# Gated MLP: the second pair's token shift moved from DMAs to TensorE, VectorE and GpSimd

## The edit

For the second pair, TensorE multiplies the upper features by a 128x256 constant `shifter`. It is zero but for an identity in columns 1 to 128, so that its first 128 columns move a row down by one and its last 128 move row 127 to row 0. The result lands in a bank of the output ring; VectorE copies it from there to h, GpSimd copies the lower features. SyncE has no program in the block any more. The first pair's shift stays with the DMAs. The constant is made at the kernel's start by a memset and a copy on VectorE.

```diff
     def measure_shifted(self, dve, seq):
-        u = seq.parity
-        wait_apart(self.nc, dve, self.c, self.shift.done[u], self.shift.total(seq), 2)
+        if seq.first:
+            wait_apart(self.nc, dve, self.c, self.shift.done, Shift.DMAS * 16, 2)
         self.moments(dve, "", seq, self.shifted(seq))
...
+                                    (c["shifter"][:, 1:P + 1], c["ident"][:, :]),
...
+                def keep_lower(ahead):
+
+                    if ahead.number >= 2:
+
+                        pool.wait_ge(vec.sem, vec.done("xn", ahead.before().before()))
+                    nc.gpsimd.tensor_copy(shift.h[ahead.parity][:, :, lower_half], quad(ahead, z)[:, :, lower_half])\
+                        .then_inc(kept, 1)
+
                 nc.gpsimd.memset(hidden[:, 2, :], 1.0).then_inc(setup, 1)
 
                 def step(ahead, front, back, done):
+                    if ahead and not ahead.first:
+                        keep_lower(ahead)
                     if front and not front.first:
                         entry.rsqrt(pool, "", front)
...
-            @block.sync
-            def _(sp):
-                def step(ahead, front, back, done):
-                    if ahead and not ahead.first:
-                        if ahead.number >= 2:
-
-                            sp.wait_ge(vec.sem, vec.done("xn", ahead.before().before()))
-                        shift.start(sp, z, ahead)
-
-                pipeline(sp, n_pairs, step, 4)
...
+                def copy_upper(ahead):
+
+                    dve.wait_ge(shifted_in, ahead.number)
+                    nc.vector.tensor_copy(
+                        shift.h[ahead.parity][:, :, upper_half],
+                        summed.bank("out", ahead)[:, 0:QUAD * D // 2].rearrange("p (a d) -> p a d", a=QUAD))\
+                        .then_inc(copied_up, 1)
+
                 def step(ahead, front, back, done):
                     if front and front.first:
                         low_half(front)
+                    if ahead and not ahead.first:
+                        copy_upper(ahead)
                     if front and not front.first:
+                        dve.wait_ge(kept, front.number)
+                        wait_apart(nc, dve, c, copied_up, front.number, 2)
                         entry.measure_shifted(dve, front)
...
+                def shifted(ahead):
+
+                    if ahead.number >= 2:
+
+                        summed.wait_drained(pe, "out", ahead.before().before())
+                    upper = quad(ahead, z)[:, :, upper_half]
+                    out = summed.bank("out", ahead)[:, 0:QUAD * D // 2].rearrange("p (a d) -> p a d", a=QUAD)
+                    nc.tensor.matmul(out, c["shifter"][:, 0:P], upper, start=True, stop=False)
+                    for a in range(1, QUAD, TILES):
+                        ins = nc.tensor.matmul(out[:, a, :], c["shifter"][:, P:2 * P], upper[:, a - 1, :],
+                                               start=False, stop=a == QUAD - 1)
+                    ins.then_inc(shifted_in, 1)
...
                         ins.then_inc(turned.filled.sem, 1)
+                    if ahead and not ahead.first:
+                        shifted(ahead)
                     if back:
                         summed.wait_free(pe, "out", back)
+                        if not back.first:
+                            pe.wait_ge(copied_up, back.number)
                         products([0, 1], back)
...
+        "shifter": sb("shifter", [P, 2 * P]),
...
+                nc.vector.memset(c["shifter"][:, :], 0.0).then_inc(ready, 1)
```

More of the change, by code:

```diff
@@ L989, in project @@
                         if seq.first:
-                            pe.wait_ge(setup_dve, 14)
+                            pe.wait_ge(setup_dve, 15)
                             pe.wait_ge(setup_pool, 6)
@@ L1609 @@
 class Shift:
+    DMAS = 3
     def __init__(self, nc, ctx, layer, h):
         self.h = h
-        self.done = [ctx.enter_context(nc.semaphore(f"shifted{layer}_{u}")) for u in range(2)]
+        self.done = ctx.enter_context(nc.semaphore(f"shifted{layer}"))
     def start(self, sp, z, seq):
-        h, done, half, whole = self.h[seq.parity], self.done[seq.parity], slice(D // 2, D), quad(seq, z)
+        h, done, half, whole = self.h[seq.parity], self.done, slice(D // 2, D), quad(seq, z)
         ends = whole[P - 1:P, :, half].rearrange("p (s a) d -> p s a d", a=TILES)
@@ L1624, in start @@
         sp.dma_start(heads[:, :, 1, :], ends[:, :, 0, :]).then_inc(done, 16)
-    def total(self, seq):
-        return 24 * seq.number + (48 - 24 * seq.parity)
 def gated_mlp(nc, n_seq, x, z, w, c, layer, shift, entry, following, next_weights):
@@ L1662, in gated_mlp @@
         setup = sem("setup")
+        shifted_in, copied_up, kept = sem("shifted_in"), sem("copied_up"), sem("kept")
+        lower_half, upper_half = slice(0, D // 2), slice(D // 2, D)
         with nc.Block() as block:
@@ L2544, in _ @@
                 nc.vector.memset(c["eps"][:, :], LN_EPS).then_inc(ready, 1)
-                dve.wait_ge(ready, 2)
+                nc.vector.memset(c["shifter"][:, :], 0.0).then_inc(ready, 1)
+                dve.wait_ge(ready, 3)
 TOKEN_PACK = {
```

## The computation

```python
def shift_token(t):
    t1, t2 = jnp.split(t, 2, axis=-1)
    t2 = jnp.pad(t2, ((0, 0), (1, 0), (0, 0)))[:, :-1]
    return jnp.concatenate([t1, t2], axis=-1)
...
h = shift_token(x)
mu = h.mean(-1, keepdims=True)
var = h.var(-1, keepdims=True)
h = (h - mu) / jnp.sqrt(var + 1e-05) * lg + lb
h = h @ w1 + b1
a, g = jnp.split(h, 2, axis=-1)
h = a * jax.nn.gelu(g, approximate=False)
x = x + h @ w2 + b2
```

## The kernel as it stood

| what | value |
|---|---|
| time, median of 3 runs | 620.69 us (620.33 to 624.39) |
| profiled execution, its own time | 624.31 us |
| its span, slowest core (core 5) | 622.5 us; all cores 613.6 to 622.5 |
| busy: TensorE / VectorE / ScalarE / GpSimd | 80% / 62% / 58% / 47% |
| mean granted TensorE clock, by core | 0.905 to 0.931 of full speed |
| DMA h<-z, three issues per pair and layer | 128.0, 127.0 and 0.5 KB |
| GpSimd tensor-tensor, 128x512 f32 (page, L684) | 1.04 us each |

### Its profile

One profiled execution on the slowest core, in us unless ns is written; L12 is line 12 of the kernel. 1 busy time (PEld: TensorE's weight loads), 2 busy tenths in 40 slices (PEclk: granted clock), 3 DMA queues, 4 the chain that ended last, 5 costly groups with the idle time before them and its releaser, 6 DMA issues. The chain is left out here.

```text
span 622.5 us, 12030 instructions; the slowest of 8 cores (613.6 to 622.5 us)
## 1 busy us (share of the span) xinstructions
PE 498.2 (80%) x4545; PEld 411.8 (66%) x4545; DVE 388.6 (62%) x949; ACT 360.9 (58%) x853; POOL 293.5 (47%) x310
## 2 busy tenths in 40 slices
PE   2788888864889986575799766788989998769995
PEld 1466666643677875554678655676778887669995
DVE  2166877856878742349788543547668777834654
ACT  2378898844568753345688542276866667423331
POOL 2274898647876600339667310343466343511110
PEclk9788999997879997778799996898989999998999
DMA  6300000005001100000000000220000000000000
GB/s 189 117 2 1 3 2 2 3 1 173 9 19 27 29 7 15 3 2 17 19 18 18 18 11 8 61 76 2 1 2 2 2 2 1 1 2 2 9 10 18
DMA packets 16270, 14.03 MB, mean 23 GB/s; under 512 B 6100, under 2 KB 14036, under 8 KB 16084
## 3 DMA queue, kind: packets, MB, share of 16 engines
q1 hardware_dynamic: 16212, 13.25, 7.7%
HBM read 9.02 MB, written 0.52 MB: 15 GB/s over the span
## 5 line engine op out<-in xcount | busy, mean ns | idle before, releaser
L2059 ACT ACTIVATE l_probs<-l_act,l_neg_max 128x256 f32<-128x256 f32 (+1 forms) x128 | 52.0, 425 | 40.4 <-DVE l_neg_max L1993 40.3
L684 POOL TENSOR_TENSOR t_probs<-t_probs,t_neg_max 128x512 f32<-128x512 f32 x48 | 48.8, 1039 | 32.3 <-DVE t_neg_max L758 32.3
L1961 POOL TENSOR_TENSOR l_probs<-l_probs,l_sums 128x512 f32<-128x512 f32 x48 | 49.1, 1040 | 30.3 <-DVE l_sums L2011 30.3
L748 DVE SCALAR_TENSOR_TENSOR t_probs<-t_tanh_qk,token_pack_sb,t_dve 128x512 f32<-128x512 f32 x48 | 33.5, 739 | 39.5 <-ACT t_tanh_qk L864 39.4
L2462 PE MATMUL e_dve<-e_sb,e_hT 128*128 128x128 f32 x248 | 35.9, 292 | 3.2 <-ACT e_hT L2414 3.2
L921 PE MATMUL t_act<-t_qk,t_q_kept 32*128 32x256 f32 (+1 forms) x256 | 31.0, 374 | 9.0 <-DVE t_probs L748 8.2
L2414 ACT ACTIVATE e_hT<-e_act 128x512 f32<-128x512 f32 x32 | 19.0, 597 | 32.7 <-PE e_act L175 32.7
L2462 PEld LDWEIGHTS e_dve<-e_sb,e_hT 128*128 128x128 f32 x248 | 33.3, 208 | 3.4 <-ACT e_hT L2414 3.4
L1174 POOL TENSOR_TENSOR w_invQ<-w_lengthsQ,minus_half 128x16 f32<-128x16 f32 x8 | 30.3, 3781 | 9.5 <-DVE w_lengthsQ L1259 9.3
L864 ACT ACTIVATE t_tanh_qk<-t_act,t_inv_beta 128x512 f32<-128x512 f32 x48 | 30.8, 706 | 6.5 <-PE t_act L921 6.4
L2124 PE MATMUL l_act<-l_kT,l_qT 64*128 64x128 f32 (+1 forms) x256 | 27.9, 346 | 6.2 <-ACT l_probs L2059 6.1
(11 more groups left out here) (310 smaller groups left out, 1597.3 us busy)
## 6 DMA issues: line engine op xcount, KB each, us to landing
w_v_mid<-w_v SPq DMA_DIRECT2D x16, 130.0 KB, 2.3
wqkv_sb<-L_ffn_wqkv SPq DMA_DIRECT2D x2, 768.0 KB, 7.9
kv_up_sb<-L_attn_w_kv_up SPq DMA_DIRECT2D x1, 1024.0 KB, 6.6
e_sb<-L_ffn_w SPq DMA_DIRECT2D x1, 1024.0 KB, 5.5
e_sb<-L_ffn_w SPq DMA_DIRECT2D x8, 128.0 KB, 5.1
w_sb<-L_ffn_w SPq DMA_DIRECT2D x2, 341.0 KB, 7.8
token_pack_sb<-token_pack SPq DMA_DIRECT2D x1, 560.5 KB, 5.8
x_sb<-x SPq DMA_DIRECT2D x2, 256.0 KB, 6.3
```

Source lines behind the costliest of these rows:

```text
L684: nc.gpsimd.tensor_tensor(p, p, neg_max[:, j, 0:len(gs)].unsqueeze(2) .broadcast_to((P, len(gs), P * (t + 1))), ALU.add).then_inc(shifted. ...
L748: nc.vector.scalar_tensor_tensor(probs[:, j % SLOTS, :], tanh_qk[:, j % TANHS, :], alpha, to_dve.bank("bil" + name, back)[:, :], ALU.mult, ...
L1961: nc.gpsimd.tensor_tensor(p, p, sums[:, at, 0:len(hs)].unsqueeze(2) .broadcast_to((P, len(hs), P * (t + 1))), ALU.mult).then_inc(divided.s ...
L2059: ins = nc.scalar.activation(probs[:, at % SLOTS, s * width:(s + 1) * width], bank[:, s * width:(s + 1) * width], ACT.Exp, bias=neg_max[:, ...
```

## On the chip

New time over old: 0.9706, so faster.

The changed kernel takes 604.38 us (median of 4, 600.5 to 604.69) against 620.89 us (620.33 to 624.39) for the kernel before: ratio 0.9706, 95% interval 0.968 to 0.9733, so 16.5 us less by the medians and, by the ratio, some 18 us less. The mean span over all cores fell by 18.8 us, from 616.6 us (12 executions of the kernel before) to 597.7 us (4 of the changed one). In some executions, whatever the kernel, the cores of one die run at a lower clock and the time is longer; every time and ratio from here on leaves those out. The profiled execution took 604.44 us, its slowest core (core 7) 602.5 us; the cores span 593.5 to 602.5 us with a mean granted TensorE clock of 0.925 to 0.947, against 0.905 to 0.931 before.

The account below looks back on a forecast made before the run. It took VectorE's wait for the second pair's shift DMAs, which leaves TensorE idle, as the limit. Closed gaps of 11.5 us plus 2.5 us of clock, less some tenths for the constant, gave about 13.7 us less: 607 us, range 602 to 611.5.

Parts of the forecast that it names:

- this wait: Second pair's token shift in each gated MLP: VectorE idles 8.17 us (layer 0) and 8.16 us (layer 1) for the DMA.
- the TensorE gaps close: Before the second pair's transposes in each gated MLP: TensorE's idle 6.26 and 5.23 us both vanish, 11.5 us.
- this chain: Layer 0, from VectorE's release to the second pair's transposes: 4.15 us, now 245.35 to 249.5, before TensorE runs out at 251.02.
- What the new work costs: Second pair's shift: matmuls 0.8 us in TensorE's wait for the low half, PSUM copy 0.4 us on VectorE, lower half on idle GpSimd.
- The constant's memset and copy: At the kernel's start, the extra constant costs VectorE some tenths of a microsecond, under the loads.
- The clock of the matmuls behind the gap: The 24 output matmuls after each gap run faster if TensorE's clock holds; 2.5 us taken.
- its own bound of 3.4: Output matmuls of both layers, at 2.84 us instead of 4.96 and 4.17: up to 2.1 + 1.3 = 3.4 us returned.
- priced as free: Shift matmuls, estimated at 0.8 us, fall into the gap in which TensorE waits for the low half.
- The forecast way to no gain: Later stages: denser TensorE is granted a lower clock, eating most of the gain, about 617 us; within 1% had chance 0.05.

## Review

### Why the prediction was right, and where its sum was short

- **The cause of the gain, as measured.** A token shift sent 127 rows of a 128-row tile in one SBUF-to-SBUF DMA. It ran at 16 GB/s, on about one of sixteen DMA engines, and released VectorE 11.1 us after each gated MLP opened; everything behind it in VectorE's order, and TensorE through it, stood still. The change takes the transfer away. The forecast took this wait as it stood and did not ask why it was so long. What shows that it was this transfer: with nothing changed but that DMA cut into 112 and 15 rows, VectorE was released 4.2 us after the opening and the kernel took 604.06 us (ratio 0.9721, 0.9688 to 0.9754), against 604.38 (0.9706, 0.968 to 0.9733) with the shift on TensorE.
- **That the TensorE gaps close, 11.5 us: right.** They were 6.22 and 5.13 us (medians over the cores) and are 0.10 and 0.07: 11.2 us. From VectorE's first instruction behind the shift to the transposes it took 4.15 us (248.78 to 252.93 us of the span), as before. The forecast saw this chain end 1.5 us before TensorE would run out of work; that slack was used up, since TensorE came to the end of the gated products 1.6 us earlier in layer 0, and the gap closed all the same.
- **What the new work costs: right.** VectorE's copy took 0.42 us against an estimate of 0.4, the shift matmuls 1.0 us against 0.8, in a stretch in which TensorE waited anyway. The constant's memset and copy, put at some tenths of a microsecond, took 0.27 and 0.21 us of VectorE at the kernel's start.
- **The clock of the matmuls behind the gap, 2.5 us: right in mechanism, too small.** Transposes and output matmuls went from 5.62 and 4.88 to 3.27 us each, 4.0 us in sum; the forecast took less than its own bound of 3.4 and left the transposes' own share out.
- **The step that failed: the shift matmuls were priced as free and no more.** The forecast put them where TensorE waits anyway, and its sum has no term for what they do to the matmuls after them, the first pair's 18 gated products. These fell from 6.00 and 7.08 to 4.43 and 4.46 us, by 4.2 us together, because the 1.0 us of shift matmuls in the 2.3 us before them kept TensorE at its upper clock (1.00 instead of a mean of 0.72 in layer 0). Without the shift matmuls in the changed kernel they took 5.98 and 7.01 us again.
- **That clock alone is worth nothing, and only a part of it reached the time here.** With the shift matmuls added to the kernel before and the DMAs kept, the products were as fast in layer 1 (4.46 us), the gap behind them grew by the same amount, and the time did not move (ratio 1.0007, 0.9984 to 1.0029). In the changed kernel the shift matmuls shorten the two blocks by 3.1 us, but the mean span of the cores by 1.5 us (599.27 to 597.74), and the time of the slowest core by an amount within its noise (604.93 to 604.38).
- **The forecast way to no gain, a lower clock in later stages: it did not happen.** The stage between the two blocks takes 97.81 us against 97.86, what follows the second block 219.2 against 222.3 (mean over the cores), and the mean granted clock of the cores rose from between 0.905 and 0.931 to between 0.925 and 0.947.
- **How near the forecast came is partly luck.** It said 607 us, 13.7 us less. The two blocks lose 19.35 us, 5.7 us more than that sum, which taken off 620.69 us would be 601.3 us, below the forecast's range of 602 to 611.5; the median of the slowest core fell by only 16.5 us. The larger sample lies nearer to the blocks: the mean span over all cores fell by 18.8 us (616.6 to 597.7), and the ratio's interval, 0.968 to 0.9733, is 16.6 to 19.9 us of 620.89.
- **What stays open.** In the two profiled executions the mean core spends 1.3 us more ahead of the first block than before and 3.1 us less behind the second. The cores enter the first block at 235.4 to 242.0 us before and 234.4 to 245.4 us after, so their own spread is larger than either. Whether a part of this comes with the change, such as the making of the constant at the start, was not separated.

### What to carry to other kernels

When a wait ends in a DMA, look at the transfer's GB/s and its share of the DMA engines before moving the work to another engine. Here a share of 0.08, little over one engine of sixteen, came with the shape and not with the size, and a cut of the rows (127 into 112 and 15) gave the whole gain, within the noise, with one edit. Where TensorE is what the rest waits for, price a gap twice: by its own length and by what the matmuls behind it lose in clock (4.0 us beside 11.2 us of gaps here). A speed-up ahead of a wait that still ends at the same time only lengthens the wait.

### What the runs showed of the hardware that was not expected

- 127 KB in 127 rows moved at 16 GB/s, and the issue of the next DMA on the queue took 7.18 us; 128 KB in 128 rows ran at 133 GB/s. With the 127 rows cut into 112 and 15, the transfers together ran at 119 and 135 GB/s in two successive microseconds, and the issue behind them took 0.68 us.
- 1.0 us of matmuls between the first pair's transposes and its gated products changed the clock of the 18 products behind them: 1.00 with the added matmuls, a mean of 0.71 without, in a kernel that otherwise differs only in where VectorE's copy reads. With the matmuls added to the kernel before and the DMAs kept, the products of two of eight cores still took 6.00 us in layer 0, as without them, instead of 4.43.
